# A routed feed-forward stage whose results are added to the output in memory: four buffers for finished tiles instead of two, six buffers for loaded expert weights instead of five

## The chip, the cores and the metric

The kernel runs on one core of one Trainium2 chip. The metric is the device time of one execution in microseconds (us), as the median of three runs. Tensor engine (TensorE), vector engine (VectorE), scalar engine (ScalarE), GpSimd and the DMA-issuing SyncE are PE, DVE, ACT, POOL and SP in the rows.

## What is computed

The reference, cut to what matters here (the attention that produces `x` comes first and is not touched by the change):

```python
x = hidden_states.reshape(-1, h)                     # 2048 tokens of 512
scores = jax.nn.sigmoid(x @ gate_w)                  # 16 experts
_, selected = jax.lax.top_k(scores + expert_bias[None, :], 2)
top_scores = ...                                     # the two scores, normalised to sum 1
shared = jax.nn.silu(x @ shared_gate_w) * (x @ shared_up_w) @ shared_down_w
comb = jnp.zeros((T, E)).at[jnp.arange(T)[:, None], selected].add(top_scores)
for e in range(E):
    g, u = jnp.split(x @ experts_gate_up[e], 2, axis=-1)
    routed = routed + comb[:, e:e+1] * (jax.nn.silu(g) * u @ experts_down[e])
return x + shared + routed
```

With these inputs the router fills, for experts 0 to 15, this many tiles of up to 128 tokens: 6, 3, 6, 3, 3, 1, 1, 3, 1, 1, 2, 1, 3, 1, 3, 1. These are 39 tiles, numbered 0 to 38 here; a new expert begins at tiles 6, 9, 15, 18, 21, 22, 23, 26, 27, 28, 30, 31, 34, 35 and 38. A token goes to two experts, so tiles of one expert never share a row of the output, and tiles of two experts can.

## The kernel before, in words

There is no scheduler: each engine has its own program, and semaphores order them. The first half (attention, normalisation, router, shared expert) ends around 245 us. Then the expert stage runs over the 39 tiles.

One tile t goes through these steps. POOL gathers its 128 rows from memory into one of four `xg` buffers (`gather`, L453). PE transposes them (L896), ACT and DVE split the result into a high part `xh` (L678) and a low part `xl` (L1331), and PE forms gate and up in 12 matmuls (`up`, L956, product at L852 to L854). ACT applies silu (`sigm`, L720), DVE multiplies by the up half and the routing share (`gate`, L1339). PE transposes that (L964), ACT and DVE split it again (L726, L1344), PE forms the output tile in 6 matmuls (`down`, L974), ACT copies it from PSUM to a buffer `y2` (`copy_y`, L733), and POOL adds it to the output in memory by an indirect DMA (`scatter`, L467). The engines are skewed: in step t PE does `down(t - 4)`, the transposes of tile t + 1 and `up(t)`; ACT copies tile t - 3; POOL first issues scatter t - 4, then, once tile t has given its `xg` buffer back, gather t + 4.

Three orders matter for the change.

- **Scatters.** An add to a row reads it and writes it back, so a scatter of a new expert must not start before the last scatters of the expert before have landed. There are two `y2` buffers, each with its semaphore `y_st`. A table `other_i`, made on the chip (L1293 to L1295), tells each scatter how many landings of the other buffer to wait for; within one expert it asks for one fewer. `copy_y` of tile t waits until scatter t - 2 has landed, since it writes the same buffer. All scatters wait for the stores of `x_sb` into the output first (`o_st`, L504).
- **Weights.** Each expert's 1.5 MB is loaded by SP into one of five `w_raw` buffers (`load_expert`, L326), one expert after the other (L381): the gate and up part when the expert five earlier has done its last `up`, the down part when it has done its last `down`. Before use, ACT copies the weights to a rounded `w_high` (`split_high`, L655) and DVE puts the rest into `w_low` (`split_low`, L1249), which lies on `w_raw`. A table `next_i` says at which step: three tiles before the expert's first one.
- **The end.** The last eight scatters go in a row of their own (L522).

The lines that say most:

```python
                g.wait_ge(e_yev, t + 2)                               # L459
                    landed = g.value_load(other_i[0:1, bass.ds(t, 1)], ...)
                    g.wait_ge(y_st[1 - p], landed)
                a.wait_ge(e_y, t + 2)                                 # L730
                    a.wait_ge(y_st[s], 16 * earlier)
                act(y2[:, s, :], ps_y[s][:], ACT.Copy).then_inc(e_yev, 1)
```

Of the kernel before, what the change touches and what calls it, by code (L numbers as in the profile page):

```python
# [37 lines left out]
FIRST, GROUP, LAST = 5, 4, 2  # L38
# [3 lines left out]
RING = 5  # L42
AHEAD = 3
GATHERS = 4
WCOLS = KC * 2 * F + FC * H
ZCOLS = H + E
TOPK = int(N * 0.3)
# [41 lines left out]
def build(nc, x, ctx_in, wq_in, wk_in, gamma_in, gate_w_in, bias_in, sgate_in, sup_in, sdown_in, egu_in, edown_in, out):  # L89
    stack = ExitStack()  # L90
    with stack:
# [20 lines left out]
        x_sb = sb("x_sb", [P, T, H])  # L112
# [77 lines left out]
        last_rows = sb("last_rows", [P, 2 * GATHERS], i32)  # L190
        same_f = sb("same_f", [1, SLOT_TILES])
        other_base = sb("other_base", [1, SLOT_TILES + 1])
        other_i = sb("other_i", [1, SLOT_TILES], i32)


        def place(*sets):

            made = []
            for tensors in sets[:-1]:
# [10 lines left out]
        (xnT, z_sb, _, sim, sig, w_sh, slot_a0, slot_a1, hT), (xnT_low, _, w_sh_high, z_high, _, w_sh_low), (_, w_raw), (w_high, w_low) = place(  # L210
            [("xnT", [P, HALF, H], f32), ("z_sb", [P, 4, H], f32), ("high_0", [P, WCOLS], f32), ("sim", [P, T, N], f32),
             ("sig", [P, HALF, N], f32), ("w_sh", [P, 1, WCOLS], f32), ("slot_a0", [P, T, 3, SLOT_TILES], bf16),
             ("slot_a1", [P, T, 3, SLOT_TILES], bf16), ("hT", [P, 2, F], f32)],
            [("xnT_low", [P, HALF, H], f32r), ("up_to_high_2", [P, (RING - 1) * WCOLS - HALF * H], f32),
             ("w_sh_high", [P, KC * 2 * F], f32r), ("z_high", [P, 2, H], f32r), ("raw_0_and_1", [P, 2, WCOLS], f32),
             ("w_sh_low", [P, KC * 2 * F], f32r)],
            [("high_of_raw", [P, RING, WCOLS], f32), ("w_raw", [P, RING, WCOLS], f32)],
            [("w_high", [P, RING, WCOLS], f32r), ("w_low", [P, RING, WCOLS], f32r)])
# [67 lines left out]
        o_st = sem("o_st")  # L286
        y_st = [sem(f"y_st{i}") for i in range(2)]
# [8 lines left out]
        def raw(e):  # L296

            return row(w_raw, (e + 4) % RING)

        def split(e):  # L300

            return row(w_high, (e + 2) % RING), row(w_low, (e + 4) % RING)
# [8 lines left out]
        def _(sp):  # L311
# [38 lines left out]
            def store_out(h):  # L350
                hs = slice(h * HALF, (h + 1) * HALF)
                sp.wait_ge(xs_rd, hs.stop)
                sp.dma_start(out_rows[:, hs, :], x_sb[:, hs, :]).then_inc(o_st, 16)
# [20 lines left out]
            sp.wait_ge(inv_mm, 1)  # L374
            sp.wait_ge(ex_ld, 128)
            load_expert(4)
            store_out(1)

            sp.wait_ge(tab_rd, 4)
            with sp.Fori(RING, E) as e:  # L380
# [1014 lines left out]
```

## Time and profile before

| | us |
|---|---|
| median of three runs (lowest, highest) | 490.51 (489.86, 493.79) |
| the profiled execution | 492.95 |
| its span, first to last instruction | 491.2 |
| busy: PE, DVE, ACT, POOL | 366.2, 284.4, 235.0, 208.8 |

The span is 1.75 us shorter than the profiled execution's own time, and that execution took 2.4 us more than the median. The busy times are means over stages that have different limits: the expert stage alone is what the change touches. Of it the page gives the DMA issues too: 39 gathers, 39 scatters (31 and 8) and 16 loads of expert weights, of which 13 fall into the stage. Starts in the views below are in us from the start of the span.

### The profile page before, as it was taken

How to read it: one execution, taken by the hardware profiler on the slowest of the kernel's cores; microseconds unless marked ns; L12 is line 12 of the kernel's file. 1: busy time of each engine (PE TensorE's matmuls, PEld its weight loads, DVE VectorE, ACT ScalarE, POOL GpSimd, SP SyncE). 2: the span in 40 equal slices, each digit the busy share in tenths (PEclk: the TensorE clock that was granted, in tenths of full speed). 3: DMA queues.
4: the chain of work that ended last, by engine and by line, in shares of the span. 5: the costliest groups of instructions: out<-in, count | busy, mean ns of one | idle time of the engine just before them, and what ended most of it. 6: DMA issues, size and time to landing. Idle time of an engine off the chain costs nothing.

```text
span 491.2 us, 7521 instructions
## 1 busy us (share of the span) xinstructions
PE 366.2 (75%) x1592; PEld 253.2 (52%) x1593; DVE 284.4 (58%) x667; ACT 235.0 (48%) x457; POOL 208.8 (42%) x173
## 2 busy tenths in 40 slices
PE   3950009579959989919798989999998878879910
PEld 3310005354425566616476868777776656657600
DVE  0999986899975509999152233534846636363400
ACT  2778928246355555702433323555744553635310
POOL 2040000271420565735862375566856346354331
PEclk9995557799999999978999999999999889989975
DMA  7920000220000750500377789577759588865451
GB/s 230 382 86 0 1 0 0 73 101 1 1 1 1 255 194 1 182 1 0 88 248 271 173 168 220 116 194 162 198 167 276 177 213 225 274 133 88 60 64 21
DMA packets 33224, 61.97 MB, mean 126 GB/s; under 512 B 5104, under 2 KB 6384, under 8 KB 33200
## 3 DMA queue, kind: packets, MB, share of 16 engines
q1 hardware_dynamic: 24464, 40.94, 25.3%
q0 software_dynamic: 8736, 20.77, 21.2%
q8 instruction: 8, 0.13, 0.1%
q14 instruction: 16, 0.13, 0.1%
HBM read 42.70 MB, written 19.01 MB: 126 GB/s over the span
## 4 chain that ended last, share of the span: by engine, by line
DMA 31%; PE 30%; DVE 17%; issue 10%; ACT 5%; POOL 4%; SPq 1%; POOLq 1%; DVEq 0%; ACTq 0%
DMA out<-y,row_i 20%; DMA out<-y,last_rows 5%; PE ps_gu L868 4%; PE ps_s L816 3%; PE ps_s L800 3%; DMA out<-x_sb 3%; DVE ctx_sb L1069 2%; PE ps_y L886 2%; PE ps_gu L852 2%; PE ps_s L814 2%; PE ps_gu L854 2%; PE ps_gu L853 2%; PE ps_m L829 1%; POOL out L467 1%; PE ps_y L852 1%
## 5 line engine op out<-in xcount | busy, mean ns | idle before, releaser
L467 POOL DMA_INDIRECT out<-y,row_i x31 | 52.1, 1680 | 68.1 <-DMA out<-y,row_i 36.6
L1331 DVE TENSOR_TENSOR xl<-ps_s,xh 128x512 fp32r<-128x512 f32 x39 | 26.9, 690 | 84.6 <-ACT xh L678 84.6
L852 PE MATMUL ps_gu<-w_high,xh 128*128 x156 | 66.7, 427 | 2.4 <-issue 0.9
L453 POOL DMA_INDIRECT xg<-z_dram,tok_i x39 | 57.8, 1483 | 21.6 <-issue 8.8
L853 PE MATMUL ps_gu<-w_low,xh 128*128 x156 | 62.6, 401 | 0.0
L854 PE MATMUL ps_gu<-w_high,xl 128*128 x156 | 62.6, 401 | 0.0
L1249 DVE TENSOR_TENSOR w_low<-w_raw,w_high (+1 forms) x16 | 54.3, 3396 | 11.7 <-issue 9.6
L733 ACT ACTIVATE y<-ps_y 128x512 f32<-128x512 f32 x39 | 23.2, 594 | 73.2 <-DMA out<-y,row_i 49.5
L655 ACT ACTIVATE w_high<-w_raw (+1 forms) x16 | 44.4, 2774 | 11.5 <-DMA w_raw<-in_L_ffn_experts_down 7.6
L432 POOL TENSOR_TENSOR hb<-sg,upc 128x256 f32<-128x256 f32 x16 | 16.3, 1018 | 65.3 <-ACT upc L637 65.3
L427 POOL TENSOR_SCALAR z_sb<-x_sb,rstd,nb 128x512 f32<-128x512 f32 x16 | 14.1, 895 | 64.6 <-DVE nb L1197 58.7
L852 PE MATMUL ps_y<-w_high,hh 128*128 x78 | 32.6, 418 | 7.4 <-issue 6.7
L852 PEld LDWEIGHTS ps_gu<-w_high,xh 128*128 128x128 f32 x156 | 30.4, 195 | 10.6 <-issue 5.3
L1339 DVE SCALAR_TENSOR_TENSOR hb<-ps_gu,xg,sg 128x256 f32<-128x256 f32 x39 | 18.8, 482 | 27.8 <-ACT sg L720 24.8
L854 PEld LDWEIGHTS ps_gu<-w_high,xl 128*128 128x128 f32 x156 | 30.4, 195 | 6.3
L853 PEld LDWEIGHTS ps_gu<-w_low,xh 128*128 128x128 f32 x156 | 30.5, 196 | 5.2
L720 ACT ACTIVATE sg<-ps_gu 128x256 f32<-128x256 f32 x39 | 15.2, 391 | 37.4 <-PE ps_gu L854 37.4
L1069 DVE TENSOR_SCALAR_CACHE_REDUCE ctx_sb<-sim,cur 128x512 uint8<-128x512 f32 x46 | 31.3, 742 | 0.3
L854 PE MATMUL ps_y<-w_high,hl 128*128 x78 | 30.7, 393 | 0.0
L853 PE MATMUL ps_y<-w_low,hh 128*128 x78 | 30.5, 391 | 0.0
L886 PE MATMUL ps_y<-w_sh,hT 128*128 128x512 f32 x64 | 29.9, 593 | 0.0
L868 PE MATMUL ps_gu<-w_sh,xnT 128*128 128x512 f32 x64 | 28.7, 594 | 0.0
(233 smaller groups left out, 766.9 us busy)
## 6 DMA issues: line engine op xcount, KB each, us to landing
w_raw<-in_L_ffn_experts_gate_up SPq DMA_DIRECT2D x16, 1024.0 KB, 6.1
w_raw<-in_L_ffn_experts_down SPq DMA_DIRECT2D x16, 512.0 KB, 6.2
x_sb<-in_x SPq DMA_DIRECT2D x4, 1024.0 KB, 9.2
z_dram<-z_sb SPq DMA_DIRECT2D x16, 256.0 KB, 2.5
out<-x_sb SPq DMA_DIRECT2D x2, 2048.0 KB, 11.0
xg<-z_dram,tok_i POOLq DMA_INDIRECT x39, 5.2
w_sh<-in_L_ffn_shared_gate_w SPq DMA_DIRECT2D x1, 512.0 KB, 12.9
w_sh<-in_L_ffn_shared_up_w SPq DMA_DIRECT2D x1, 512.0 KB, 11.6
```

The costliest lines, as they stand in the source:

```text
L453: g.indirect_dma_start(out=xg[:, t % GATHERS, :], out_offset=None, in_=z_dram, in_offset=bass.IndirectOffsetOnAxis(ap=tok_i[:, t:t + 1], a ...
L467: g.indirect_dma_start(out=out, out_offset=bass.IndirectOffsetOnAxis(ap=slots, axis=0), in_=y2[:, p, :], in_offset=None, compute_op=ALU.ad ...
L655: act(split(e)[0], raw(e), ACT.Copy).then_inc(wh_rd, 1)
L733: act(y2[:, s, :], ps_y[s][:], ACT.Copy).then_inc(e_yev, 1)
L852: mm(bank, high[:, ks], w_of(w[0], k), start=(k == 0), stop=False)
L853: mm(bank, high[:, ks], w_of(w[1], k), start=False, stop=False)
L854: last = mm(bank, low[:, ks], w_of(w[0], k), start=False, stop=(k == n - 1))
L868: last = mm(ps_gu[s][:], xnT[:, i % HALF, k * P:(k + 1) * P], w_gu(w_sh[:, 0, :], k), start=(k == 0), stop=(k == KC - 1))
L886: last = mm(ps_y[s][:], hT[:, s, k * P:(k + 1) * P], w_dn(w_sh[:, 0, :], k), start=(k == 0), stop=(k == FC - 1))
L1069: last = v.tensor_scalar(junk[:, j, :], sim[:, o + j, :], cur[:, 0, j:j + 1], 0.0, ALU.is_ge, ALU.add, accum_out=cnt[:, j:j + 1])
L1249: v.tensor_tensor(low, raw(e), high.bitcast(f32), ALU.subtract).then_inc(wl_rd, 1)
L1331: v.tensor_tensor(xl[:, s, :], ps_s[s][:], xh[:, s, :].bitcast(f32), ALU.subtract).then_inc(e_xl, 1)
```

## The change

- Four `y` buffers (two `y2`, two `y2_late`, the latter on a part of `x_sb` that is free by then), each with its semaphore; a scatter waits for the three others. The table `more_i` gives 16 where a new expert begins and 0 otherwise, so that within an expert it waits for the scatters four earlier only. Scatters 1 to 4 wait for every one before them.
- POOL issues scatter t - 5 in step t (before: t - 4); the last nine scatters stand in a row of their own.
- Six `w_raw` buffers; the sixth lies on the first tiles of `x_sb`. SP's order before the loop is another one: expert 3 is loaded when the slot tables are done, the second half of the output's first store goes in two pieces ahead of expert 4, expert 5 is loaded outside the loop, and the loop starts at expert 6. `w_high` keeps five buffers, so ACT waits for the last `down` of the expert five earlier by itself.
- A weight split goes in three parts of 1024 columns: ACT does two ahead of `sigm` and one behind it, DVE one ahead of `gate` and two behind it, one step later than before on ACT.
- The last steps: PE does the `down` of tiles 34 to 36 ahead of the last `up`, and ACT and DVE follow that order. Nine steps instead of five stand ahead of the loop.

The diff, cut to its core:

```diff
-FIRST, GROUP, LAST = 5, 4, 2
+FIRST, GROUP, LAST = 9, 4, 2
+LOADED = 6
+YBUFS = 4
+LAG = 5
+PARTS = 3
...
-            return row(w_raw, (e + 4) % RING)
+            return row(w_raw, e % LOADED)
...
+            store_out(HALF, T - TB, o_st)
+            store_out(T - TB, T, o_st)
...
+            for e in range(RING, LOADED):
+                sp.wait_ge(ex_ld, 32 * e)
+                load_expert(e)
...
-                done = sp.value_load(free_i[0:1, bass.ds(e, 1)], min_val=1, max_val=SLOT_TILES)
+                done = sp.value_load(free_i[0:1, bass.ds(e - (LOADED - RING), 1)], min_val=1, max_val=SLOT_TILES)
...
-            def scatter(t, p, slots):
+            def scatter(c, slots, k=None):
+                t = c if k is None else GROUP * k + c
                 g.wait_ge(e_yev, t + 2)
...
+                for back in range(1, YBUFS):
+                    if k is not None:
+                        g.wait_ge(y_st[(c - back) % YBUFS], more + 16 * (k + (c - back) // YBUFS))
+                    elif c - back >= YBUFS:
+                        g.wait_ge(y_st[(c - back) % YBUFS], more + 16 * ((c - back) // YBUFS))
+                    elif c >= back:
+                        g.wait_ge(y_st[(c - back) % YBUFS], 16)
...
-                if t >= 4:
-                    scatter(t - 4, t % 2, row_i[:, t - 4:t - 3])
+                if t >= LAG:
+                    scatter(t - LAG, row_i[:, t - LAG:t - LAG + 1])
...
-                act(split(e)[0], raw(e), ACT.Copy).then_inc(wh_rd, 1)
+                for c in parts:
+                    act(split(e)[0][:, c * PART:(c + 1) * PART], raw(e)[:, c * PART:(c + 1) * PART], ACT.Copy).then_inc(wh_rd, 1)
...
+                if u is not None or c >= 1:
+                    e = next_expert(t - 1)
+                    split_next(e, (0, 1))
                 sigm(t, s)
-                split_next(t)
+                if u is not None or c >= 1:
+                    split_next(e, (2,))
...
-            step(GROUP * g + tl, tl, None)
-            for t in range(tl - 3, tl + 1):
...
+            last_down(tl - 4)
+            h_transposes(GROUP * g + tl - 2, tl % 2)
+            last_down(tl - 3)
+            last_down(tl - 2)
+            h_transposes(GROUP * g + tb, tb % 2)
+            up(GROUP * g + tl, tl % 2, expert_of(GROUP * g + tl))
+            last_down(tb)
+            h_transposes(GROUP * g + tl, tl % 2)
+            last_down(tl)
...
-            st.link(v.tensor_tensor(same_f[:, 1:], te_f[:, 1:], te_f[:, 0:SLOT_TILES - 1], ALU.is_equal))
+            st.link(v.tensor_tensor(more_f[:, 1:], te_f[:, 1:], te_f[:, 0:SLOT_TILES - 1], ALU.is_gt))
+            st.link(v.scalar_tensor_tensor(more_f[:, 1:], te_f[:, 1:], E - 0.5, more_f[:, 1:], ALU.is_gt, ALU.max))
+            st.mark(v.tensor_scalar(more_i[:, 1:], more_f[:, 1:], 16.0, None, ALU.mult))
```

On SP, where the shared expert ends and the expert stage begins, the rows before were these (the routing shares, experts 3 and 4, then the second half of the output's first store as one transfer of eight tiles):

```order
50 L369 DMA z_dram<-share 128x16x16
51 L334 DMA w_raw<-in_L_ffn_experts_gate_up 128x4x512
52 L338 DMA w_raw<-in_L_ffn_experts_down 128x2x512
53 L334 DMA w_raw<-in_L_ffn_experts_gate_up 128x4x512
54 L338 DMA w_raw<-in_L_ffn_experts_down 128x2x512
55 L353 DMA out<-x_sb 128x8x512
```

and now they are:

```order
50 L378 DMA z_dram<-share 128x16x16
51 L344 DMA w_raw<-in_L_ffn_experts_gate_up 128x4x512
52 L348 DMA w_raw<-in_L_ffn_experts_down 128x2x512
53 L362 DMA out<-x_sb 128x4x512 x2
54 L344 DMA w_raw<-in_L_ffn_experts_gate_up 128x4x512
55 L348 DMA w_raw<-in_L_ffn_experts_down 128x2x512
56 L344 DMA w_raw<-in_L_ffn_experts_gate_up 128x4x512
57 L348 DMA w_raw<-in_L_ffn_experts_down 128x2x512
```

The store moved ahead of expert 4 and became two transfers of four tiles, and expert 5 stands behind expert 4.

On POOL, from the first gathers (the `xg` rows) over the last additions of the shared expert to the first scatters (the `out<-y` rows), before:

```order
71 L453 DMA xg<-z_dram,tok_i 128x528 x2
72 L436 TENSOR_TENSOR x_sb<-x_sb,ysb 128x512 x4
73 L453 DMA xg<-z_dram,tok_i 128x528 x4
74 L467 DMA out<-y,row_i 2176x512
75 L453 DMA xg<-z_dram,tok_i 128x528
76 L467 DMA out<-y,row_i 2176x512
77 L453 DMA xg<-z_dram,tok_i 128x528
```

and now:

```order
71 L449 TENSOR_TENSOR x_sb<-x_sb,ysb 128x512 x4
72 L466 DMA xg<-z_dram,tok_i 128x528 x5
73 L485 DMA out<-y,row_i 2176x512
74 L466 DMA xg<-z_dram,tok_i 128x528
75 L485 DMA out<-y,row_i 2176x512
76 L466 DMA xg<-z_dram,tok_i 128x528
77 L485 DMA out<-y_late,row_i 2176x512
```

The first scatter stands behind five gathers of the stage instead of four, and the third takes its tile from a late buffer.

On ACT, in a step of the loop that splits weights, before (`hh` is the copy of tile t - 2, `sg` the silu of tile t, `y` the copy of tile t - 3):

```order
204 L726 ACTIVATE hh<-ps_h 128x256
205 L720 ACTIVATE sg<-ps_gu 128x256
206 L736 ISA
207 L736 TENSOR_LOAD next_i
208 L736 ISA x2
209 L737 COMPARE_AND_BRANCH
210 L652 ISA
211 L655 ISA x2
212 L655 ACTIVATE w_high<-w_raw 128x3072
213 L737 UNCONDITIONAL_BRANCH
214 L733 ACTIVATE y<-ps_y 128x512
```

and now, from the first of the three parts on:

```order
317 L676 ACTIVATE w_high<-w_raw 128x1024
318 L676 ISA
319 L676 ACTIVATE w_high<-w_raw 128x1024
320 L764 UNCONDITIONAL_BRANCH
321 L738 REGISTER_ALU
322 L741 ACTIVATE sg<-ps_gu 128x256
323 L764 COMPARE_AND_BRANCH
324 L676 ISA x2
325 L676 ACTIVATE w_high<-w_raw 128x1024
326 L764 UNCONDITIONAL_BRANCH
327 L753 ISA
328 L758 ACTIVATE y_late<-ps_y 128x512
```

One row of 3072 columns behind the silu became two rows of 1024 ahead of it and one behind it.

## Rows read from the trace of the kernel before

**Rows 1.** The page: share of the span by line, on the chain that ended last

```profile
DMA out<-y,row_i 20%; DMA out<-y,last_rows 5%; PE ps_gu L868 4%; PE ps_s L816 3%; PE ps_s L800 3%; DMA out<-x_sb 3%; DVE ctx_sb L1069 2%; PE ps_y L886 2%; PE ps_gu L852 2%; PE ps_s L814 2%; PE ps_gu L854 2%; PE ps_gu L853 2%; PE ps_m L829 1%; POOL out L467 1%; PE ps_y L852 1%
```

**Rows 2.** Windows: length, busy PE, PEld, DVE, ACT, POOL; clock; DMA share; GB/s

```profile
356.30:435.70 79.40, 66.04 (x291) 49.80 (x289) 40.53 (x43) 38.79 (x55) 39.22 (x24) 0.96 0.76 215
469.00:491.20 22.20, 0.00 (x1) 0.00 (x0) 0.00 (x0) 1.19 (x2) 4.62 (x3) 0.60 0.38 47
```

**Rows 3.** Waits from 290 to 491: total us, times, longest

```profile
ACT y L733 <- DMA out<-y,row_i: 40.0, 12, 5.0
POOL out L467 <- DMA out<-y,row_i: 38.9, 13, 5.7
```

**Rows 4.** Timeline of PE: first matmul of `up` of tiles 4, 12, 13, 23

```profile
262.00 0.49 PE L852 MATMUL ps_gu<-w_high,xh 128*128 x1
...
304.22 0.48 PE L852 MATMUL ps_gu<-w_high,xh 128*128 x1
...
308.98 0.48 PE L852 MATMUL ps_gu<-w_high,xh 128*128 x1
...
361.18 0.48 PE L852 MATMUL ps_gu<-w_high,xh 128*128 x1
```

**Rows 5.** Chain of waits: start, us; scatters from issue to landing

```profile
373.00 8.33 DMA out<-y,row_i
...
425.30 7.39 DMA out<-y,row_i
...
442.46 4.55 DMA out<-y,row_i
...
447.81 4.89 DMA out<-y,last_rows
...
473.87 4.96 DMA out<-y,last_rows
...
479.58 1.54 POOL out L467
```

**Rows 6.** Timeline of POOL: scatters (L467) and gathers (L453), idle before

```profile
309.39 0.99 POOL L453 DMA_INDIRECT xg<-z_dram,tok_i  x1 [1.91 <-PE ps_s L896]
...
334.68 1.58 POOL L467 DMA_INDIRECT out<-y,row_i  x1 [0.30 <-issue]
336.56 0.99 POOL L453 DMA_INDIRECT xg<-z_dram,tok_i  x1 [0.30 <-issue]
337.85 1.58 POOL L467 DMA_INDIRECT out<-y,row_i  x1 [0.30 <-issue]
...
403.04 4.47 POOL L467 DMA_INDIRECT out<-y,row_i  x1 [0.31 <-issue]
```

**Rows 7.** Timeline of DVE: a `gate` (L1339) and a weight split (L1249)

```profile
307.78 0.48 DVE L1339 SCALAR_TENSOR_TENSOR hb<-ps_gu,xg,sg 128x256 f32<-128x256 f32 x1 [1.70 <-ACT sg L720]
...
402.70 3.36 DVE L1249 TENSOR_TENSOR w_low<-w_raw,w_high  x1 [0.80 <-issue]
```

**Rows 8.** Timeline of SP: loads of experts 10 and 15, gate and up part

```profile
372.27 0.39 SPq L334 DMA_DIRECT2D w_raw<-in_L_ffn_experts_gate_up  x1
...
424.28 0.39 SPq L334 DMA_DIRECT2D w_raw<-in_L_ffn_experts_gate_up  x1
```

**Rows 9.** Chain of waits at the head of the expert stage: start, us

```profile
234.86 1.28 POOL x_sb L436
...
237.02 3.58 DMA xg<-z_dram,tok_i
...
240.74 0.63 PE ps_s L896 x4
...
252.81 14.38 DMA out<-x_sb
```

**Rows 10.** The page: DMA issues, KB each, median us to landing

```profile
out<-x_sb SPq DMA_DIRECT2D x2, 2048.0 KB, 11.0
```

**Rows 11.** Timeline of ACT: a weight split before the change

```profile
308.37 2.77 ACT L655 ACTIVATE w_high<-w_raw  x1 [0.74 <-DMA w_raw<-in_L_ffn_experts_down]
```

More of the change, by code:

```diff
@@ L46 @@
 ZCOLS = H + E
+PARTS = 3
+PART = WCOLS // PARTS
 TOPK = int(N * 0.3)
@@ L285, in build @@
             "tr", "xh", "xl", "gu", "sg", "h", "htr", "hh", "hl", "y", "yev"))
-        o_st = sem("o_st")
-        y_st = [sem(f"y_st{i}") for i in range(2)]
+        x_st, o_st = sem("x_st"), sem("o_st")
+        y_st = [sem(f"y_st{i}") for i in range(YBUFS)]
         def w_gu(w, k):
@@ L348, in _, with store_out @@
             out_rows = out[0:B * N, :].rearrange("(t p) n -> p t n", p=P)
[L350 to L353, printed above, removed]
+            def store_out(first, last, landed):
+                sp.wait_ge(xs_rd, last)
+                sp.dma_start(out_rows[:, first:last, :], x_sb[:, first:last, :]).then_inc(landed, 16)
             load_expert(0)
@@ L518, in _ @@
                         step(GROUP * u + t)
-            rest = 2 * GATHERS
-            g.tensor_copy(last_rows[:], row_i[:, bass.ds(GROUP * k + (first - 4), rest)]).then_inc(lr_rd, 1)
+            rest = LAG + GATHERS
+            g.tensor_copy(last_rows[:], row_i[:, bass.ds(GROUP * k + (first - LAG), rest)]).then_inc(lr_rd, 1)
             g.wait_ge(lr_rd, 1)
-            for t in range(first - 4, first - 4 + rest):
-                j = t - (first - 4)
-                scatter(GROUP * k + t, t % 2, last_rows[:, j:j + 1])
-            for p in range(2):
-                g.wait_ge(y_st[p], 16 * (GROUP // 2 * k + (first + 5 - p) // 2))
+            for t in range(first - LAG, first - LAG + rest):
+                j = t - (first - LAG)
+                scatter(t, last_rows[:, j:j + 1], k)
+            for p in range(YBUFS):
+                g.wait_ge(y_st[p], 16 * (k + (first + 7 - p) // YBUFS))
         @block.scalar
@@ L1242, in _, with split_low @@
             v.tensor_tensor(share[:], prod[:, 0], prod[:, 1], ALU.add).then_inc(share_rd, 1)
-            def split_low(e):
-                d.wait_ge(wh_rd, e + 1)
-                if not isinstance(e, int):
-                    d.nop(nofuse=True)
+            def split_low(e, parts=range(PARTS)):
                 high, low = split(e)
-                v.tensor_tensor(low, raw(e), high.bitcast(f32), ALU.subtract).then_inc(wl_rd, 1)
+                for c in parts:
+                    d.wait_ge(wh_rd, PARTS * e + (c + 1))
+                    if not isinstance(e, int):
+                        d.nop(nofuse=True)
+                    cs = slice(c * PART, (c + 1) * PART)
+                    v.tensor_tensor(low[:, cs], raw(e)[:, cs], high[:, cs].bitcast(f32), ALU.subtract).then_inc(wl_rd, 1)
             d.wait_ge(pre_mm, 1)
```

136 lines of the change are left out of this document (71 added, 65 removed).

## The prediction, made before the changed kernel ran

> **What bounds the kernel now.** I read the chain of waits first. Over the whole span its largest line is the scatter, 20% and 5% in its two forms [rows 1]. Then the waits from 290 us on: ACT's copy of a finished tile waits 40.0 us for scatters to land, and POOL's scatters wait 38.9 us for other scatters [rows 3]. Then the windows: between 356.3 and 435.7 us, tiles 22 to 33, PE is busy for 66.0 of 79.4 us, and after 469 us it has nothing left while 22.2 us pass [rows 2]. So the expert stage is bound by the adds to the output, most in its second half, where an expert has one or two tiles.
>
> Three sizes from the rows carry the sum.
>
> PE's own pace: `up` of tiles 12 and 13 start 308.98 - 304.22 = 4.76 us apart, with no gap [rows 4]. From tile 13 to 23 it takes 52.2 us for ten tiles, 4.6 more than 47.6. The weights of five experts (3 to 7) are split in that time, so a split costs PE 0.9.
>
> A scatter from issue to landing: alone 4.55, 4.89 and 4.96, mean 4.8. With weights loading beside it, from 373 to 425 us, six of them stand in the chain: 8.33, 8.57, 7.57, 6.80, 7.78, 7.39, mean 7.7 (the first and the last of the six and the first and the last load of that stretch stand in [rows 5, 8]). From a landing to the next scatter that waited for it: 442.46 + 4.55 = 447.01, next 447.81, so 0.8 [rows 5]. A step of the chain from one expert to the next thus costs 5.6 us alone and 8.5 beside a load. PE needs 4.76 for a tile, so a one-tile expert is always slower in memory than on PE.
>
> Scatters of one expert follow each other on POOL after 337.85 - 334.68 = 3.2 us with a gather between, and 1.58 + 0.30 = 1.9 without [rows 6].
>
> **The change, part by part.** *Head of the stage.* Before, the 2 MB store of 14.38 us held the first scatter until 267 [rows 9]. Now its halves are issued at about 236.2, when POOL's addition that starts at 234.86 is done, and at 251; the second lands before scatter 0 is due (below), so this wait goes. But the first half meets gather 0, which starts at 237.02 and whose landing starts PE at 240.74 [rows 9]. The store takes half of 11.0 us [rows 10], 5.5, so it covers that gather. Cost between 0 (the gather slips through) and 4 (it waits for the whole); I take 2. Tile 4 then starts at 262.0 + 2 = 264.0 [rows 4] and PE goes on at 4.76.
>
> *First scatters.* Scatters 1 to 4 wait for each other although they are of one expert: scatter 0 is possible 6.5 us after the start of `up(4)` (worked out under the scatter lag), at 270.5, and four steps of 5.6 make it 293 for scatter 4, landed by 298. ACT wants its buffer for tile 8 only behind the silu of tile 11, 264 + 7 x 4.76 + 4 = 301. This costs nothing; the two added buffers hide it, and with two as before PE would stand from tile 5 on.
>
> *Splits in three parts.* The 2.77 us of ACT [rows 11] and 3.36 of DVE [rows 7] stay; two parts now lie in the time in which ACT waits for `up`. Between 0 and the 0.9 of before; I take 0.5. Extra branches and the new wait for `down` of the expert five earlier stand before ACT's silu, and behind them wait the silu and the copies; the expert that it waits for has ended at least four tiles earlier, so nothing.
>
> *Scatter lag.* Scatter t - 4 now follows gather t + 4 instead of preceding it: `up` of tile 12 at 304.22, its gate ends at 308.26 [rows 7], the gather starts at 309.39 and takes 0.99 [rows 6], plus 0.30: 6.5 us after the start of `up(t)`. Behind a scatter that waits, POOL's queue holds the gather of a tile that PE wants three steps later; when the wait is long, the copies hold PE back as much, so I count it once. Tile 20's scatter is possible at `up(24)` + 6.5. Five splits (experts 3 to 7) lie ahead: 264.0 + 20 x 4.76 + 5 x 0.5 + 6.5 = 368.2. The chain says the same: tile 17 at 353.4, one loaded step to tile 18, two of 3.2 to tile 20: 368.3.
>
> *From tile 20 on the chain leads.* Experts begin at 21, 22, 23, 26, 27, 28, 30, 31, 34, 35 and 38. Four buffers don't shorten these eleven steps; they let the tiles of one expert go together and PE run ahead. Loads: six buffers let experts 11 to 15 load one after the other until about tile 33 is on PE, so the steps to 21, 22, 23, 26 and 27 meet loads, and the six after it don't. 5 x 8.5 + 6 x 5.6 = 76.1. Within experts: 24, 25 and 29 at 3.2, and 32, 33, 36 and 37 at 1.9: 17.2 (9.6 + 7.6). Scatter 38 starts at 368.3 + 93.3 = 461.6. PE is ahead: `up(38)` stands behind the `down` of tile 36, which needs tile 34 copied and so scatter 30 landed, at 431.6 + 4.8 = 436.4, and tile 38 is copied some 10 us later. So the new order at the end costs and brings nothing; the chain hides it, and without the chain the end would be PE's, as priced in the first rival.
>
> *POOL held by splits.* The scatter at 403.04 takes 4.47 us instead of 1.58, and it lies beside the split of 402.70 to 406.06 [rows 6, 7]. Each third is shorter, but two follow each other. Between 0 and 2.9 for each scatter hit; I take 3 us for all on the chain. The Trainium skill, page "SBUF — State Buffer", section "Who interferes with whom", has GpSimd and VectorE share a pair of ports as an exclusive lock; it found that `tensor_tensor`, the kind of this split, did not hold up the writing of DMA descriptors. By that these 3 us would be none and the time 472. The trace says otherwise: the scatter ended only after the split did.
>
> *Sum.* 461.6 + 3 + 4.8 to land = 469.4. From landing to the end of the span: 479.58 + 4.96 = 484.5 to 491.2, so 6.7 [rows 5]: a span of 476. The profiled execution took 1.75 more than its span and 2.4 more than the median, so 476.1 + 1.75 - 2.4 = 475.4, say 475: 15 us or 3.1% faster. About 1%, 5 us, is what a measurement of this kernel can tell from no change.
>
> **The rivals.** *The scatters stay clear of the loads.* If the loads end early enough that the five steps take 5.6 instead of 8.5, 14.5 us go: 461. Below that PE is the floor: `up(38)` at 264 + 34 x 4.76 + 13 x 0.5 = 432.3, tile 37 copied 5 later, its scatter 0.8 later, a step of 5.6, landing 4.8, end 6.7: 455.2, less 0.7: about 455. For it: experts load one buffer earlier. Against it: the same 1.5 MB for each expert still comes while the stage runs, and one at a time. 461.
>
> *Scatters in flight lengthen each other.* With four buffers three scatters of an expert are under way. If each beside a load needs the 7.7 - 1.6 = 6.1 of its transfer for itself, the third lands 1.6 + 18.3 = 19.9 after the first was issued, instead of 6.4 + 7.7 = 14.1: about 6 us each for tiles 18 to 20 and 23 to 25. 475 + 12 = 487, within 1%. For it: DMA engines are busy for 0.76 of that stretch [rows 2]. Against it: the six loaded landings above had gathers beside them too. The skill's page "DMA: Bandwidth & Descriptors", section "Queues, rings and completion order", has each DMA engine go round its queues; POOL's transfers are then one queue's share together. By that rule this rival is the case; no row here shows three scatters at once.
>
> *Slower: the DMA engines fill up.* The loads, now a buffer ahead and each waiting for the one before, slip with the scatters, so that 28, 30 and 31 meet them too. Eight steps instead of five are then loaded; if the landing beside a load grows from 7.7 to 10, that is 5 x 2.3 + 3 x 5.2 = 27 us: 502. It decides (slower by over 1%) from a loaded landing of 9.1 on eight steps. For it: the share of 0.76 grows as the stage shrinks. Against: the largest landing of before in the chain is 8.57.
>
> That the buffers don't relieve anything, because scatters 1 to 4 stay in a row, was priced above: nothing.
>
> **How the numbers follow.** The forecast 0.55, scatters clear of loads 0.20, lengthened by each other 0.17, slower 0.08. The forecast's own bounds: -2 and +2 for gather 0, -2.5 and +2 for five splits, -3 and +6 for POOL held; together some 468 to 485. The range reaches to the second and third case: 458 to 489. Faster: 0.55 + 0.20 and a part of the third, 0.05, make 0.80; same 0.12; slower 0.08.
>
> **What would show it.** Right: the copy of a finished tile waits for landings hardly at all before tile 24 or so; the chain from there to the end is scatters in every expert step; landings beside loads near 7.7; PE at 4.8 to 5.1 a tile from 5 to 24, its gaps after that; scatter 38 near 462. Gather 0 lands near 242.6. Wrong: PE without gaps to the end (461 or less); landings of tiles 20 and 25 over 10 us (487); loads still running at tile 31 (502).

## The result, and the profile after

The changed kernel took 475.31 us (median), the kernel before 490.54 on the same chip: a ratio of 0.967, 95% interval 0.963 to 0.971. That is faster by 15 us; 475 was predicted. The profiled execution took 474.91 us and has a span of 472.7 us. The later runs were on other chips, where the kernel before took 492.4 to 492.7 us; there the changed kernel took 477.6 us (0.973, 0.968 to 0.978). Differences between kernels are read from these ratios. The ratios leave out executions that took over 1.5% more than the fastest of their kernel, such as one of the four here (484.69 us); the medians hold all of them.

The page's chain by line (its first and largest line), to set beside [rows 1]: scatters still end the program, but with 14% of the span in their four forms (6, 4, 2 and 2) in place of 25%.

```profile
DMA out<-y,row_i 6%; PE ps_gu L897 5%; PE ps_gu L881 4%; PE ps_gu L883 4%; PE ps_gu L882 4%; DMA out<-y_late,row_i 4%; PE ps_s L845 3%; PE ps_s L829 3%; DMA xg<-z_dram,tok_i 2%; DMA out<-y,last_rows 2%; PE ps_y L881 2%; PE ps_s L925 2%; PE ps_y L883 2%; PE ps_y L882 2%; DMA out<-y_late,last_rows 2%
```

The windows of the same two stretches as in [rows 2], tiles 22 to 33 (from the start of `up` of tile 22 to that of tile 34) and what follows the last matmul. The same twelve tiles pass in 68.7 us in place of 79.4; PE is busy for 90% of that in place of 83%. The end is about as long as before.

```profile
350.70:419.38 68.68, 61.55 (x292) 48.71 (x290) 41.82 (x58) 40.30 (x70) 35.29 (x24) 0.98 0.85 230
451.30:472.70 21.40, 0.04 (x1) 0.00 (x0) 0.00 (x0) 0.60 (x1) 6.11 (x4) 0.55 0.37 49
```

The waits from 290 us on. Before, [rows 3] hold only the scatters of the loop; the last eight have rows of their own:

```profile
POOL out L467 <- DMA out<-y,last_rows: 11.5, 3, 4.2
...
ACT y L733 <- DMA out<-y,last_rows: 10.4, 4, 4.8
```

So ACT's copies waited 50.4 us for landings and GpSimd's scatters 50.4 us for other scatters. After, the copies hardly wait for landings (4.3 us, in the two waits below, both behind 390 us); the scatters still wait 40.9 us, in four forms whose rows sum up to that.

```profile
POOL out L485 <- DMA out<-y,row_i: 17.9, 6, 5.3
...
POOL out L485 <- DMA out<-y,last_rows: 9.6, 2, 4.9
POOL out L485 <- DMA out<-y_late,row_i: 9.4, 3, 4.6
...
ACT y_late L758 <- DMA out<-y_late,row_i: 4.3, 2, 2.6
...
POOL out L485 <- DMA out<-y_late,last_rows: 4.0, 1, 4.0
```

The starts of `up` of tiles 12, 13 and 23 on PE's timeline, as in [rows 4]. From tile 13 to 23, with five splits, 49.74 us pass: (49.74 - 47.6) / 5 = 0.43 for a split.

```profile
300.29 0.48 PE L881 MATMUL ps_gu<-w_high,xh 128*128 x1
...
305.75 0.48 PE L881 MATMUL ps_gu<-w_high,xh 128*128 x1
...
355.49 0.48 PE L881 MATMUL ps_gu<-w_high,xh 128*128 x1
```

The chain of waits from scatter 20 on, as in [rows 5]. Four landings beside a load take 7.0 to 7.5 us; the ones behind them 4.6 to 5.6. Scatter 38 starts at 461.20.

```profile
369.46 7.53 DMA out<-y,row_i
...
377.89 7.50 DMA out<-y,row_i
...
386.28 7.42 DMA out<-y_late,row_i
...
400.87 6.99 DMA out<-y,row_i
...
408.74 5.11 DMA out<-y_late,row_i
...
424.24 4.83 DMA out<-y,row_i
...
461.20 1.54 POOL out L485
```

The last load on SP's queue [rows 8] and the page's two stores of half the output each [rows 10]: the last load starts 21.8 us earlier than before.

```profile
402.50 0.39 SPq L344 DMA_DIRECT2D w_raw<-in_L_ffn_experts_gate_up  x1
```

```profile
out<-x_sb SPq DMA_DIRECT2D x2, 1024.0 KB, 4.9
```

The head of the stage, in the chain of waits [rows 9]: gather 0 starts 4.5 us earlier than before and takes 4.32 us in place of 3.58.

```profile
232.56 4.32 DMA xg<-z_dram,tok_i
...
237.01 0.64 PE ps_s L925 x4
```

The 0.74 us more lie in GpSimd's own instruction, as the timelines of GpSimd before, then of GpSimd, VectorE and SP after show: it takes 1.96 us in place of 1.19, beside split parts. From its end to the landing 2.36 us pass, 2.39 before, although the first half of the store was issued 1.84 us ahead of it.

```profile
237.02 1.19 POOL L453 DMA_INDIRECT xg<-z_dram,tok_i  x1 [0.19 <-issue]
...
232.56 1.96 POOL L466 DMA_INDIRECT xg<-z_dram,tok_i  x1 [0.18 <-issue]
...
224.43 10.15 DVE L1286 TENSOR_TENSOR w_low<-w_raw,w_high 128x1024 fp32r<-128x1024 f32 x6
...
230.72 0.38 SPq L362 DMA_DIRECT2D out<-x_sb  x1
```

But the early start is lost again in tile 1. VectorE's timeline first, then GpSimd's: three split parts of expert 2 take 7.47 us there, where a third alone takes 1.2, beside GpSimd's shared adds (L449); the low half of tile 1's tokens (`xl`) waits behind them, and PE's `up` of tile 1 after that.

```profile
239.52 7.47 DVE L1286 TENSOR_TENSOR w_low<-w_raw,w_high 128x1024 fp32r<-128x1024 f32 x3 [0.43 <-ACT w_high L676]
246.92 0.68 DVE L1370 TENSOR_TENSOR xl<-ps_s,xh 128x512 fp32r<-128x512 f32 x1
```

```profile
238.96 2.51 POOL L449 TENSOR_TENSOR x_sb<-x_sb,ysb 128x512 f32<-128x512 f32 x2
241.95 3.97 POOL L449 TENSOR_TENSOR x_sb<-x_sb,ysb 128x512 f32<-128x512 f32 x2 [0.48 <-ACT ysb L668]
```

The last change stands where the split meets GpSimd's instructions that issue the scatters and gathers [rows 6, 7]. In the timelines after, GpSimd's and then VectorE's, a scatter issued 0.02 us behind the start of a part still takes 1.58 us; the longest of this trace takes 2.35, against 4.47 before.

```profile
369.46 1.58 POOL L485 DMA_INDIRECT out<-y,row_i  x1 [0.30 <-issue]
```

```profile
369.44 1.27 DVE L1286 TENSOR_TENSOR w_low<-w_raw,w_high  x1 [0.21 <-issue]
...
371.10 2.36 DVE L1286 TENSOR_TENSOR w_low<-w_raw,w_high  x2
```

### The profile page after: what moved, and what is told of

Its sections match the earlier page's. It is cut to its first block, busy times and chain, and to the rows that moved or that the text cites. A ratio compares the mean times of both kernels' runs of the same rounds, so it can differ in the third digit from the quotient of the medians.

```text
span 472.7 us, 7848 instructions
## 1 busy us (share of the span) xinstructions
PE 358.9 (76%) x1592; PEld 251.9 (53%) x1593; DVE 291.0 (62%) x699; ACT 237.6 (50%) x489; POOL 189.2 (40%) x172
## 4 chain that ended last, share of the span: by engine, by line
PE 42%; DMA 17%; issue 16%; DVE 8%; POOL 8%; ACT 4%; POOLq 1%; SPq 1%; DVEq 1%; ACTq 0%
DMA out<-y,row_i 6%; PE ps_gu L897 5%; PE ps_gu L881 4%; PE ps_gu L883 4%; PE ps_gu L882 4%; DMA out<-y_late,row_i 4%; PE ps_s L845 3%; PE ps_s L829 3%; DMA xg<-z_dram,tok_i 2%; DMA out<-y,last_rows 2%; PE ps_y L881 2%; PE ps_s L925 2%; PE ps_y L883 2%; PE ps_y L882 2%; DMA out<-y_late,last_rows 2%
## 5 line engine op out<-in xcount | busy, mean ns | idle before, releaser
L1286 DVE TENSOR_TENSOR w_low<-w_raw,w_high (+1 forms) x48 | 64.2, 1372 | 15.2 <-ACT w_high L676 14.0
L466 POOL DMA_INDIRECT xg<-z_dram,tok_i x39 | 44.2, 1134 | 42.3 <-PE ps_s L925 13.6
L676 ACT ACTIVATE w_high<-w_raw (+1 forms) x48 | 48.6, 1051 | 11.3 <-issue 8.3
L445 POOL TENSOR_TENSOR hb<-sg,upc 128x256 f32<-128x256 f32 x16 | 15.2, 947 | 63.6 <-ACT upc L656 63.6
L440 POOL TENSOR_SCALAR z_sb<-x_sb,rstd,nb 128x512 f32<-128x512 f32 x16 | 14.1, 897 | 63.7 <-DVE nb L1232 57.2
L485 POOL DMA_INDIRECT out<-y_late,row_i x14 | 23.4, 1671 | 35.2 <-DMA out<-y,row_i 13.2
L485 POOL DMA_INDIRECT out<-y,row_i x16 | 26.5, 1656 | 15.5 <-issue 8.2
L925 PE MATMUL ps_s<-ident,xg 128*128 128x128 f32 x156 | 23.5, 273 | 8.5 <-DMA xg<-z_dram,tok_i 8.4
```

Source lines behind the costliest of these rows:

```text
L466: g.indirect_dma_start(out=xg[:, t % GATHERS, :], out_offset=None, in_=z_dram, in_offset=bass.IndirectOffsetOnAxis(ap=tok_i[:, t:t + 1], a ...
L485: g.indirect_dma_start(out=out, out_offset=bass.IndirectOffsetOnAxis(ap=slots, axis=0), in_=y_buf(c % YBUFS), in_offset=None, compute_op=A ...
L676: act(split(e)[0][:, c * PART:(c + 1) * PART], raw(e)[:, c * PART:(c + 1) * PART], ACT.Copy).then_inc(wh_rd, 1)
L925: last = tr(ps_s[s][:, k * P:(k + 1) * P], xg[:, s4, k * P:(k + 1) * P], ident[:])
L1286: v.tensor_tensor(low[:, cs], raw(e)[:, cs], high[:, cs].bitcast(f32), ALU.subtract).then_inc(wl_rd, 1)
```

## The experiments

Each kernel is the changed kernel with the edit shown. The table gives the medians, the ratio to the kernel before on the same chip, and four checkpoints of the profiled execution in us: `up` of tile 23, scatter 20, scatter 38, and the time from scatter 20 to 38. All come from the timelines of PE and GpSimd. Three chips took four kernels each: two buffers to old end; changed again, four steps, late split and short loads; the last four.

| kernel | us | ratio (95%) | up 23 | s20 | s38 | s20 to s38 |
|---|---|---|---|---|---|---|
| before, first chip | 490.5 | 1 | 361.2 | 373.0 | 479.6 | 106.6 |
| changed, first chip | 475.3 | 0.967 (0.963, 0.971) | 355.5 | 369.5 | 461.2 | 91.7 |
| changed, again | 477.6 | 0.973 (0.968, 0.978) | 355.6 | 368.9 | 462.2 | 93.3 |
| two buffers | 479.8 | 0.975 (0.968, 0.982) | 358.4 | 365.6 | 467.4 | 101.9 |
| five loaded | 485.6 | 0.986 (0.979, 0.993) | 355.3 | 368.9 | 472.1 | 103.2 |
| whole splits | 489.2 | 0.994 (0.989, 0.998) | 361.1 | 373.7 | 470.6 | 96.9 |
| old end | 479.0 | 0.975 (0.968, 0.983) | 357.9 | 371.0 | 464.6 | 93.6 |
| four steps | 475.8 | 0.968 (0.963, 0.973) | 357.6 | 364.8 | 458.8 | 94.0 |
| late split | 474.8 | 0.966 (0.962, 0.971) | 354.3 | 367.3 | 460.5 | 93.2 |
| short loads | 470.5 | 0.956 (0.951, 0.960) | 357.2 | 370.2 | 456.7 | 86.5 |
| only splits | 482.2 | 0.978 (0.975, 0.982) | 353.5 | 360.8 | 463.3 | 102.6 |
| only buffers | 492.4 | 1.000 (0.996, 1.003) | 361.7 | 375.0 | 477.2 | 102.2 |
| four steps and late split | 476.5 | 0.970 (0.965, 0.976) | 359.0 | 366.4 | 462.1 | 95.7 |
| own rows | 460.6 | 0.934 (0.930, 0.938) | 356.4 | 369.5 | 447.4 | 77.9 |

**Two buffers.**

```
-YBUFS = 4
+YBUFS = 2
-LAG = 5
+LAG = 4
```

> The changed kernel with two buffers for finished tiles in place of four and scatters four steps behind in place of five; six loaded experts, the new order of the last steps and the splits in three parts stay. My theory, that most of the time saved comes from scatters of one expert that no longer wait for each other: each of the runs of three tiles (23 to 25, 31 to 33, 35 to 37) took about 3.2 us less with four buffers (from issue 23 to issue 25 9.25 us in the trace before, 6.34 after), three or four such runs lie on the chain behind step 20, and the chain of the scatters leads earlier with two buffers: 9 to 13 us lost, 484 to 488 us. Rival one, that the gain comes from the six loaded experts and the splits, and the buffers only matter where POOL would wait anyway: under 3 us lost, 475 to 478 us. Rival two, that it all hangs on the buffers: 490 us or more.

Measured: no loss that the intervals show. The part of the theory on the chain holds: from scatter 20 to 38 it takes 8.6 us longer than in the changed kernel run again. What it missed is that scatters four steps behind enter the chain 3.3 us sooner, and that the rest is within the noise. So two more buffers and one more step of lag, taken together, are worth about 1% at most, as the intervals go.

**Five loaded experts.**

```
-LOADED = 6
+LOADED = 5
```

> The changed kernel with five loaded experts in place of six; all else stays. With five, the load of expert e again waits for the tile that ends expert e-5, not e-6. Theory: the last load is issued about 20 us later than at 402.50/403.25 us, so the scatters 26 to 28 fall beside a load again, each 2 to 2.7 us longer to land (7.5 against 4.8 to 5.1), while one or two early ones fall clear of one: 3 to 5 us lost, 478 to 480 us. Rival one, that the place of the loads makes no difference, since as many scatters fall beside one wherever they lie: within 1 us of 475. Rival two, that the tensor engine waits for a load that comes late: over 6 us lost, with waits for the split weights ahead of an up.

Measured: 0.013 of the time before, 6.5 us, more than the theory expected and as much as rival two did. The chain of waits shows the theory's mechanism: three landings beside late loads take 8.2 to 9.0 us; the last load starts at 421.05 us (402.50 in the changed kernel, 424.28 before).

```profile
401.77 8.15 DMA out<-y,row_i
...
410.80 9.03 DMA out<-y_late,row_i
...
420.65 8.82 DMA out<-y_late,row_i
```

Scatters 26, 27 and 28, which start at 410.80, 420.65 and 430.30, wait for these landings, and the steps that lead to them take 28.5 us in place of 19.8 in the changed kernel run again: 8.8 of the 9.9 us that scatter 20 to 38 gets longer. Loads that come late, rival two's reason, are in the trace as well: ScalarE stands idle 4.39, 4.88 and 4.96 us for one ahead of a split (the second in the row below), against 1.5 at most in the changed kernel's two traces. But of the chain only scatter 25, behind the second of them, is held by it, for under 2 us, and PE's waits from 360 to 450 us name no split weights. So most of the loss is the theory's, at more than its price.

```profile
396.23 2.01 ACT L676 ACTIVATE w_high<-w_raw  x2 [4.88 <-DMA w_raw<-in_L_ffn_experts_down]
```

**Whole splits.**

```
-PARTS = 3
+PARTS = 1
-                    split_next(e, (0, 1))
                 sigm(t, s)
-                    split_next(e, (2,))
+                split_next(next_expert(t), (0,))
```

(and on VectorE likewise behind the gate.)

> The changed kernel with the split of an expert's weights in one part, behind the sigmoid on ScalarE and behind the gate on VectorE, as in the kernel before; all else stays. Theory: the tensor engine loses 0.9 us for each split of an expert in place of 0.43, and the shared adds and the gate of GpSimd at 226 to 236 us take 2.2 us longer beside whole splits, so that the gathers begin 2.2 us later; against that, tile 1 is not held by split parts that wait for GpSimd's adds (2 us back). The chain behind step 20 hides the rest except where it holds GpSimd: 0 to 4 us lost, 475 to 479 us, and most likely 2. Rival one, that the split in parts is what saved the time of step 23 to 28: over 6 us lost. Rival two, that parts cost more than they bring, by tile 1: 1 to 3 us faster, 472 to 474.

Measured: 0.021 of the time before, 10 us, some three quarters of what the change wins by these ratios. Rival one had this size, not the theory. The profiled execution is the shortest of its kind (484.0 of 484.0 to 492.2), so its trace shows only a part. Two places are in it. First the tensor engine: tiles 13 to 23 take 55.36 us, (55.36 - 47.6) / 5 = 1.55 for a split, more than the 0.92 of the kernel before. ACT's timeline fits it: it stands idle 1.4 to 2.0 us ahead of four of the five splits (0.74 before, [rows 11]), where the change has put a register read and a wait for the `down` of an older tile; the idle time is put down to a `down` in the row below, to issue or a load in others. That the wait itself takes the time isn't shown: the row below is the split of expert 3, which has no expert five earlier to wait for.

```profile
305.46 2.77 ACT L676 ACTIVATE w_high<-w_raw  x1 [1.98 <-PE ps_y L879]
```

Second GpSimd, in its timeline and VectorE's: a scatter and a gather end 1.5 and 0.9 us after the split that lies over them, not after their own 1.6 and 1.0 us.

```profile
373.66 3.47 POOL L485 DMA_INDIRECT out<-y,row_i  x1 [0.49 <-issue]
377.79 3.85 POOL L466 DMA_INDIRECT xg<-z_dram,tok_i  x1 [0.66 <-issue]
```

```profile
372.32 3.36 DVE L1282 TENSOR_TENSOR w_low<-w_raw,w_high  x1 [0.93 <-issue]
...
377.41 3.36 DVE L1282 TENSOR_TENSOR w_low<-w_raw,w_high  x1 [0.41 <-issue]
```

Summed over GpSimd's scatters and gathers that start behind 300 us (57 in this run and in the changed kernel's), what each takes beyond 1.56 us (a scatter) or 0.98 us (a gather) is 23.0 us here, 24.3 in the kernel before, and 8.2 in the changed kernel. This sum is called GpSimd's excess below.

**Old end.** On all three engines the order of the last steps is put back; on TensorE:

```
-            last_down(tl - 4)
...
-            up(GROUP * g + tl, tl % 2, expert_of(GROUP * g + tl))
...
+            step(GROUP * g + tl, tl, None)
+            for t in range(tl - 3, tl + 1):
```

> The changed kernel with the old order of the last steps (on TensorE up of the last tile ahead of the last downs, on ScalarE the sigmoid of the last tile ahead of the copies, on VectorE the gate of the last tile first); all else stays. Theory: the chain of scatters ends last (scatter 38 is issued at 461.20 us, while the last down ends at 451.34), so the order of TensorE's last steps costs nothing as long as each of the last five tiles is copied before its scatter: within 1 us, 474 to 476 us. Rival, that the new order lets scatters 34 to 36 start sooner and the chain with them: 2 to 5 us lost, 477 to 480 us, with a scatter from 33 on that waits for a copy and not for a landing.

Measured: the ratio is that of the changed kernel run again to 0.0024, with intervals that cover each other; scatter 20 to 38 takes 93.6 us against 93.3. One scatter of the end is released by a copy, the rival's sign (35, at 454.86), but its step takes 5.66 us against 5.69. The new order brings nothing that can be seen, as expected; under some 4 us the intervals could not show it.

**The changed kernel again**, the base for the next three, on one chip with them, and by its ratio for the others.

> The changed kernel itself, once more, beside the next three on the same chip, since the kernels so far ran on a chip on which the kernel before took 492.4 us in place of 490.5. Expected 475 to 478 us, by the ratio 0.967; scatter 20 at 369 to 372 us, and 92 to 94 us from scatter 20 to scatter 38.

Measured as expected, with scatter 20 at 368.88.

**Four steps.**

```
-LAG = 5
+LAG = 4
```

> The changed kernel with scatters four steps behind the gathers in place of five; four buffers and all else stay. Theory, formed on the run with two buffers: that one issued scatter 20 at 365.57 us, where the kernels with five steps issued it at 368.9 to 371.0, and only then lost 9 us to its buffers (101.9 us from scatter 20 to 38, against 91.7). So five steps enter the chain of scatters one step of 4.8 us late, and four steps keep the 92 to 94 us behind it: scatter 38 at 457 to 460 us, 3 to 5 us faster than the changed kernel. Rival one: scatters four steps behind wait on GpSimd for a copy or a landing while a gather is queued behind them, TensorE gets its tokens late, and the pace of tiles 5 to 20 falls from 4.9 us: 0 to 4 us slower. Rival two: only the chain of landings counts and it starts where TensorE lets it: within 1 us.

Measured: scatter 20 comes 4.1 us sooner and scatter 38 3.4; the medians differ by 1.8 us and the intervals overlap. The checkpoints bear the theory out in this execution, which is among the shortest of its kernel (472.52 of 472.19 to 478.33); the time doesn't settle it. The trace shows rival one too: tile 13 starts 7.9 us behind tile 12.

**Late split.**

```
             low_x(0, 0)
-            split_low(2)
             for t in range(FIRST):
                 step(t, t)
+                if t == 0:
+                    split_low(2)
```

(and the same on ScalarE.)

> The changed kernel with the split of expert 2 on ScalarE and VectorE moved from ahead of step 0 to behind it; all else stays. Theory: in the trace after, three parts of that split stand ahead of the first steps on VectorE and wait for GpSimd's shared adds (239.52 to 247 us); low x of tile 1 waits behind them, tile 1 starts at 247.90 and takes 4.6 us at half clock. With the split behind, tile 1 starts 1.5 to 3 us earlier, and the tiles up to 20 with it, as in the run with whole splits, where tile 4 came 2 us sooner: 2 to 3 us faster. Rival one: the split then falls beside tile 2 or 3 and holds those: within 1 us. Rival two: TensorE's start makes no difference, since the chain of scatters starts from scatter 0, whose copy is no sooner: within 1 us, with tile 4 1.5 us or more earlier and scatter 20 not.

Measured: the lowest median of the kernels that compute the reference, 2.8 us below the changed kernel's; the intervals of the two ratios still touch, so the time doesn't settle it. The mechanism is plain in VectorE's timeline: `xl` of tile 1 no longer waits behind the split, and the three parts, clear of GpSimd's adds, take 3.50 us in place of 7.47 (8.67 in the changed kernel run again). Tile 1 starts at 246.60, 3.0 us sooner than in the changed kernel beside it; 2.0 are left at tile 4, 1.6 at scatter 20, and 1.7 at scatter 38.

```profile
244.59 0.69 DVE L1371 TENSOR_TENSOR xl<-ps_s,xh 128x512 fp32r<-128x512 f32 x1 [3.60 <-ACT xh L699]
...
247.81 3.50 DVE L1287 TENSOR_TENSOR w_low<-w_raw,w_high 128x1024 fp32r<-128x1024 f32 x3 [0.33 <-ACT w_high L676]
```

**Short loads.**

```
+                cut = slice(0, 2 * F) if done is None else slice(0, 64)
-                sp.dma_start(gu, egu_in[...]...
+                sp.dma_start(gu[:, :, cut], egu_in[...]...[:, :, cut])
```

(The down part is cut likewise, and the splits read `w_high` of other experts.)

> The changed kernel with the loads of experts 6 to 15 cut to 64 of every 512 (gate and up) or 512 (down) columns, so that 192 KB come in place of 1.5 MB; the splits of experts 3 to 15 read the rounded weights of two earlier experts, in the same sizes, so the routed experts' weights are other numbers, and nothing else is left out. Theory: a load under way lengthens the landing of a scatter (7.5 us beside one, 4.8 to 5.1 without, in the trace after), so the four loaded steps behind scatter 20 lose 2.7 us each, and some earlier ones as much: 8 to 13 us faster than the changed kernel. Rival one: landings of 7.5 us come from several scatters in flight or from the gathers between them: within 2 us. Rival two: TensorE leads again as soon as the chain is shorter: 3 to 6 us faster, with waits of the scatters for copies in place of landings.

Measured: 7.1 us below the changed kernel by the medians and 8.4 by the ratios, at the border of the theory's 8 to 13 and rival two's 3 to 6, and both are at work. The steps from scatter 20 to 23 take 5.69, 5.85 and 5.51 us in place of 8.12, 9.18 and 7.91, so it is the load that lengthens a landing. Then the scatters catch up with TensorE: in GpSimd's timeline the wait ahead of the gather in front of scatter 25 is put down to ScalarE, not to a landing, and the scatters 23 to 25 take 10.06 us in place of 6.46.

```profile
395.50 1.52 POOL L467 DMA_INDIRECT xg<-z_dram,tok_i  x1 [2.21 <-ACT y_late L759]
397.32 1.58 POOL L486 DMA_INDIRECT out<-y,row_i  x1 [0.31 <-issue]
```

**Only splits**: two buffers, four steps, five loaded experts and the old end together, all edits above; the earlier store of the output stays too, and SP's and GpSimd's order at the head with it.

> The changed kernel with two buffers, scatters four steps behind, five loaded experts and the old order of the last steps: of the change the splits in three parts stay (and the nine tiles of the first group and the places of the tensors). Theory, after the run with whole splits took 489 us: the parts are the largest single term, because GpSimd writes the descriptors of a scatter or a gather in 1.6 and 1.0 us, and in 3 to 4 us where a whole split of 3.4 us on VectorE lies over it; alone they bring 6 to 9 us: 483 to 487 us on this chip, where the kernel before takes 492.4. Rival one: the parts only pay together with four buffers, because with two the chain waits for landings at every step and a held descriptor write is hidden by them: 489 to 493. Rival two: they bring nearly everything: under 481.

Measured: 0.022 of the time before is saved, 10.8 us, a little more than the theory. The profiled execution is the shortest (477.05 of 477.05 to 482.6), so its checkpoints flatter it. GpSimd's excess is 6.3 us. The next kernel keeps the rest that stays and gains nothing by it.

**Only buffers**: five loaded experts, whole splits and the old end together.

> The changed kernel with five loaded experts, whole splits and the old order of the last steps: of the change the four buffers and the scatters five steps behind stay. Theory, by adding what the runs lost that undid one part each (five loaded about 9 us, whole splits about 11): the gain of 15 is gone, 489 to 494 us, since five steps enter the chain late and loads and held descriptor writes stretch it. Rival one: the parts of the change overlap, and four buffers alone save the three waits within an expert of 3 us each: 481 to 486. Rival two: slower than the kernel before, over 497, as the loads come beside more scatters.

Measured: nothing is left of the gain, as the theory added it up; its shortest execution took 488.97 us. Scatter 20 to 38 is 4.4 us shorter than in the kernel before, but scatter 20 comes 2.0 later; splits cost PE (54.69 - 47.6) / 5 = 1.42 each, and GpSimd's excess is 19.7 us.

**Four steps and late split**: both edits above.

> The changed kernel with both of the small edits that were faster alone: scatters four steps behind, and the split of expert 2 behind step 0. Theory: late split moves TensorE 2 us ahead up to tile 22, and scatters four steps behind follow TensorE there, so the two add up: scatter 20 at 362 to 363 us, 4 to 5 us faster than the changed kernel on the same chip (477.6): 472 to 474 us. Rival: the loads that stand beside the scatters take back what the chain wins, as with four steps alone, where 4.1 us at scatter 20 were 3.4 at scatter 38: no faster than the late split alone, 474 to 476.

Measured: no faster than either; the theory of a sum falls. GpSimd's and PE's timelines show what the rival had not named either: scatter 6 waits 6.24 us for scatter 5, which lands beside a load; the gather behind it in the queue starts late, and PE stands still for its tokens ahead of `up` of tile 13 (the rows below). PE waits for a gather ahead of tiles 10 and 12 as well, for 1.18 and 0.51 us. From tile 9 to 13 it takes 24.6 us, against 19.1 in the changed kernel.

```profile
301.87 1.58 POOL L485 DMA_INDIRECT out<-y_late,row_i  x1 [6.24 <-DMA out<-y,row_i]
303.75 0.99 POOL L466 DMA_INDIRECT xg<-z_dram,tok_i  x1 [0.30 <-issue]
```

```profile
309.44 0.63 PE L926 MATMUL ps_s<-ident,xg 128*128 128x128 f32 x4 [0.94 <-DMA xg<-z_dram,tok_i]
```

So the fifth step of lag has a use, as far as this execution shows: a gather goes ahead of the scatter that would hold it.

**Own rows.**

```
-                for back in range(1, YBUFS):
...
-                    scatter(t - LAG, row_i[:, t - LAG:t - LAG + 1])
+                    scatter(t - LAG, own_i[:, t - LAG:t - LAG + 1])
```

> The changed kernel with every scatter sent to rows of its own (128 rows by the tile's number, modulo 16) in place of its tokens' rows, and without the waits of a scatter for the landing of the three before it; what the routed experts add goes to other rows for that reason, all else is computed as before. Theory: without the chain of landings TensorE sets the pace to the end, 4.76 us a tile and 0.43 more for each split: from tile 23 at 355.6 us 15 tiles and 10 splits later the last up is at about 432, and the end 22 to 24 us behind it: a span of 452 to 458 us, 454 to 461 us in all. Rival one: what holds the scatters is not the waits but the DMA queue, which lands 512 rows of 2 KB no faster however they are issued: 470 us or more. Rival two: GpSimd itself (1.6 and 1.0 us per tile, held at times) or the loads set the pace: 462 to 469, with ups that wait for gathers or for split weights.

(A scatter carries 128 rows of 2 KB; the 512 in that text is a slip.) Measured: at the upper end of the theory, 17 us below the changed kernel's median (19 by the ratios). From `up` of tile 23 to that of tile 38 PE is busy for 78.52 of 81.90 us (next row); the changed kernel run again takes 90.0 us for them. TensorE sets the pace then, and 17 to 19 us are what the waits for landings still cost. The other rows make the landings themselves hardly quicker: their median in the loop is 5.5 us from either pair of buffers, 5.7 and 5.5 in the changed kernel.

```profile
356.40:438.30 81.90, 78.52 (x371) 62.84 (x371) 49.66 (x70) 49.09 (x87) 43.17 (x32) 0.98 0.84 207
```

## Why the prediction was right in its time, and where its steps missed

*The chain from scatter 20 on* is there as predicted: it starts at 369.46, 368.3 was forecast, and takes 91.74 us to scatter 38 against 93.3 + 3. Two terms were mis-sized and lean the same way. Four steps were loaded, not five, because the last load started at 402.50; and of the 3 us for GpSimd held by splits on the chain about one was there (2.5 us of excess in all behind 368 us). The seven steps clear of loads took 5.9 us each in place of 5.6 and gave some of it back. Landing and end took 472.7 - 461.20 = 11.5, as predicted.

*The time.* The span came out 3.3 us below the 476 of the sum. That the median still met 475 so closely is luck: the prediction took the profiled execution to lie 2.4 us above the median, as before, and this one lay 0.4 below it.

*The head.* No loss of gather 0 to the store shows, where 2 us were priced; the 0.74 us that it lost are in GpSimd's instruction beside split parts. It started 4.5 us sooner, which the prediction didn't have, and landed at 236.9 in place of 242.6. Where the splits are whole, the store is issued only 0.85 us ahead of gather 0, and the gather takes 5.02 and 5.19 us. Tile 1 gave the early start back to the split of expert 2, which the prediction didn't have either: tile 4 starts at 261.73, 264.0 was predicted. Late split shows this second cause. Why gather 0 starts sooner isn't settled: it starts anywhere from 231.85 to 235.45 in the eleven runs with other edits, and not in order of whole splits or parts. From tile 4 to scatter 20 then 3.4 us more passed than forecast, 1.6 of them in a scatter and a gather beside split parts (2.28 and 1.92 us, at 364.65 and 367.23), so that two misses nearly cancel at scatter 20.

*Scatters 1 to 4 in a row* cost nothing: ACT's copies wait for no landing before 390 us. *The end's new order* brings nothing, as old end shows.

*What failed is where the gain comes from.* The prediction let four buffers and six loaded experts carry it and gave the splits two small terms, 0.5 in place of 0.9 for PE, and 3 us on the chain for GpSimd. The step "Splits in three parts" got its 0.43 with parts, but its "so nothing" for the branches and the wait ahead of a split doesn't hold for whole ones: there a split costs PE 1.42 to 1.55 (whole splits, only buffers), against 0.92 before. The step "POOL held by splits" priced what is left and not what goes: GpSimd's excess falls from 24.3 to 8.2 us. So the parts are worth 10 us, alone or undone; buffers and lag without parts and a sixth load are worth nothing (ratio 1.000), and with parts the sixth load brings about 6 and the buffers with their lag at most some 5. These prices don't add up to one sum of 15: the parts of the change share the same waits. Which fraction of the 10 us lies on PE and which on GpSimd stays open, as no run held one and freed the other. A part can be placed: from tile 13 to 23 PE waits for no gather, neither before, nor with whole splits, nor in the changed kernel, so the 2.5 us that go there (52.2 to 49.74) are PE's.

*The sentence cited there*, from the Trainium skill, page "SBUF — State Buffer", section "Who interferes with whom", that `tensor_tensor` did not hold up descriptor writing, is at odds with this case: 3.47 and 3.85 us beside whole splits, for a scatter and a gather that take 1.58 and 0.98 alone. The same section's rule that a VectorE instruction with two SBUF inputs contends with a GpSimd instruction that reads SBUF agrees with these rows.

*The rivals.* Scatters in flight don't lengthen each other: scatter 25, the third under way, lands in 6.99 us, 13.3 us after scatter 23 was issued, where the rival had 19.9 and the forecast 14.1. Scatters clear of the loads do take 5.5 to 5.9 us a step, but TensorE leads before the 14.5 us are reached: short loads gained 7 to 8. The DMA engines don't fill up (largest landing in the chain 7.53); five loaded comes near the 9.1 of that rival, with 9.03, on three steps.

## What to carry to other kernels

Where one engine's long instruction lies over the instructions that issue the transfers, look at these instructions' own durations before adding buffers. Here the long one, cut in parts, held them far less, and the cutting, on all engines together, was worth about two thirds of this gain. A buffer more shortens a chain of landings only as far as the other waits on it allow, so price each part of a change by undoing it, and once by leaving it alone: here the right total came with the wrong shares. Keep transfers that others wait for ahead of ones that wait, and large loads out of the stretch where a chain of landings leads.

## What the runs showed of the hardware

Beside a `tensor_tensor` of 3.36 us on fp32 in SBUF, the instruction on GpSimd that issues an indirect DMA took up to 4.47 us (the kernel before) in place of 1.0 to 1.6; with parts of 1.2 us, at most 2.63 (late split). The other way round, three parts took 7.47 and 8.67 us beside GpSimd's adds and 3.50 clear of them. A scatter-add of 128 rows of 2 KB, in the chains of waits, landed in 4.6 to 5.6 us clear of loads and in 7.0 to 7.5 beside one (changed kernel), and in 8.2 to 9.0 beside the late loads of five loaded.
